# A graph network's first gather round: POOL waits for messages five groups back, and for no landings

## What was changed

Ahead of each group of the first round POOL no longer waits until the group before has landed. The wait for messages, which was for the group two back, is for the group five back. The function `rows_landed` goes. The other rounds are as they were.

```diff
 NEAR = 2
+AHEAD = 5
...
-            def rows_landed(g):
-                pool.wait_ge(r_land[g % NS], (g // NS + 1) * (16 * TPG))
-
...
             for g in range(NG):
-                if g >= NEAR:
-                    pool.wait_ge(s_msg[(g - NEAR) % 2], (g - NEAR) // 2 + 2)
-                if g:
-                    rows_landed(g - 1)
+                if g >= AHEAD:
+                    pool.wait_ge(s_msg[(g - AHEAD) % 2], (g - AHEAD) // 2 + 2)
                 gather_group(g, xw_rows, srci, slots)
```

## The computation

```python
def _L0_gnn_ref(x, edge_index, edge_attr, W, edge_w, b):
    src, dst = (edge_index[0], edge_index[1])
    xw = x @ W
    ew = edge_attr @ edge_w
    msg = xw[src] * ew
    out = jax.ops.segment_sum(msg, dst, num_segments=x.shape[0])
    return out + b
...
x = _layernorm(x + _L0_gnn_ref(x, edge_index, edge_attr_16, L0_gnn_W, L0_gnn_edge_w, L0_gnn_b), axis=-1)
x = _layernorm(x + _L1_gnn_ref(x, edge_weight, edge_type_8, src, dst, L1_gnn_weight, L1_gnn_bias), axis=-1)
x = _layernorm(x + _L2_gnn_ref(...), axis=-1)
x = _layernorm(x + _L3_gnn_ref(...), axis=-1)
```

## Baseline

| | |
|---|---|
| time, median of 3 runs | 5223.94 us (5223.72 to 5233.0) |
| the profiled execution's own time | 5221.52 us |
| its span in the profile | 5219.6 us |
| first gather round, from POOL's first gather to the end of its last | 82 to 1355 us |
| second gather round | 1412 to 2437 us |
| busy in the whole span: PE, DVE, ACT, POOL | 68%, 45%, 25%, 48% |

### One profiled run, no edit

How to read it: one execution, slowest core, us unless ns; L and a number is a source line. 1 busy time by engine, 2 the same in 40 slices (tenths; PEclk the granted TensorE clock), 3 DMA queues, 4 the chain that set the end, 5 groups by cost and what they waited for, 6 DMA issues and landing times. The chain is left out here.

```text
span 5219.6 us, 66479 instructions
## 1 busy us (share of the span) xinstructions
PE 3551.5 (68%) x22480; PEld 2311.7 (44%) x22480; DVE 2338.9 (45%) x5012; ACT 1325.8 (25%) x3052; POOL 2503.3 (48%) x2412
## 2 busy tenths in 40 slices
PE   3777777777676766665333333336777999999997
PEld 3444444444344544444222222226774555555554
DVE  6444444444355656554455454446773131121303
ACT  1122222222222222222334334434663010000101
POOL 3666666666477777775777777771110000000001
PEclk7888888898788888888555555557998999999998
DMA  3223333333233333332666666666776767867674
GB/s 91 83 85 104 108 96 95 109 105 99 91 91 100 93 98 102 98 103 85 170 193 186 185 189 190 186 190 217 248 245 230 305 226 302 306 232 304 221 304 156
DMA packets 509160, 863.94 MB, mean 166 GB/s; under 512 B 111675, under 2 KB 284775, under 8 KB 508868
## 3 DMA queue, kind: packets, MB, share of 16 engines
q1 hardware_dynamic: 345136, 545.24, 29.7%
q0 software_dynamic: 90496, 189.62, 14.4%
q10 hardware_dynamic: 73236, 125.49, 6.4%
HBM read 632.93 MB, written 227.18 MB: 165 GB/s over the span
## 5 line engine op out<-in xcount | busy, mean ns | idle before, releaser
L731 POOL DMA_INDIRECT big<-xw_rows,srci x784 | 804.4, 1026 | 538.0 <-DMA big<-xw_rows,srci 235.8
L1596 PE MATMUL psS<-big,xsb 128*128 128x448 f16 x2744 | 971.7, 354 | 16.3 <-issue 8.5
L1596 PE MATMUL psA<-big,xsb 128*128 128x448 f16 x2744 | 971.6, 354 | 0.0
L763 POOL DMA_INDIRECT big<-axt_rows,srci x784 | 801.5, 1022 | 264.4 <-issue 233.6
L731 POOL DMA_INDIRECT big<-ht_rows,reli x784 | 786.2, 1003 | 277.7 <-issue 229.8
L1340 PE MATMUL psS<-big 128*128 128x128 f32 x3136 | 529.7, 340 | 318.6 <-DMA big<-ht_rows,reli 314.9
L1340 PEld LDWEIGHTS psS<-big 128*128 128x128 f32 x3136 | 502.7, 252 | 403.2 <-DMA big<-ht_rows,reli 352.2
L1476 PE MATMUL ps<-identh,xsb 128*128 128x128 bf16 x784 | 101.5, 311 | 598.6 <-DVE xsb L2082 598.6
L1401 PE MATMUL ps<-xsb,attrT 128*128 128x512 f32 x392 | 287.1, 873 | 288.7 <-DVE big L1909 288.3
L796 POOL DMA_DIRECT2D x_rows<-y x12 | 11.3, 946 | 961.4 <-DVE y L2339 943.7
L2296 DVE SCALAR_TENSOR_TENSOR acc<-psS,invs,acc 128x448 f32 x56 | 38.3, 684 | 914.5 <-PE psA L1596 914.5
(11 more groups left out here) (273 smaller groups left out, 5008.7 us busy)
## 6 DMA issues: line engine op xcount, KB each, us to landing
big<-A_rows SPq DMA_DIRECT2D x112, 2744.0 KB, 13.8
A_rows<-xsb ACTq DMA_DIRECT2D x196, 416.0 KB, 2.6
xg_rows<-big SPq DMA_DIRECT2D x98, 512.0 KB, 3.9
big<-xg_rows SPq DMA_DIRECT2D x98, 512.0 KB, 3.7
marks_rows<-big SPq DMA_DIRECT2D x98, 354.0 KB
big<-marks_rows SPq DMA_DIRECT2D x98, 354.0 KB, 4.5
big<-srcq_list SPq DMA_DIRECT2D x98, 256.0 KB
ht_rows<-big ACTq DMA_DIRECT2D x28, 512.0 KB, 2.8
```

The source lines that it names most:

```text
L731: pool.indirect_dma_start(ring[g % len(ring)][:, j * D:(j + 1) * D], None, table[:, :], bass.IndirectOffsetOnAxis(ap=lists[:, g * TPG + j: ...
L763: pool.indirect_dma_start(wide[g % NS][:, j, :], None, axt_rows[:, :], bass.IndirectOffsetOnAxis(ap=srci[:, g * TPG + j:g * TPG + j + 1], ...
L1596: m = pe.matmul(sums, xs[:, t, k, :], Aring[:, r, :, t, :], start=(t == 0), stop=(t == NB - 1))
```

## Measured

New time over old: 0.9514, so faster.

The changed kernel takes 4971.95 us, median of 4 runs (4962.57 to 4974.9). The kernel before took 5223.83 us beside it. The ratio is 0.9514, 95% interval 0.9502 to 0.9525: 252 us less, 4.9%. The forecast was 4998 us, from 4970 to 5070.

What follows compares the result with a forecast made beforehand. The prediction took POOL's stream of gathers to set the first round's pace, with 1026 us left once landing waits go. 5224 - 236 (landing waits) + 10 (losses at TensorE and the round's ends) gave about 4998 us, range 4970 to 5070.

Steps and rivals of the forecast that it cites:

- The change takes the 235.8 us of landing waits out of POOL's own stream: First gather round: POOL's 235.8 us of waits for the group before to land go, 2.5 us a group.
- What is left is POOL's 1026 us: First gather round without landing waits: POOL's gathers, 804.4 us, plus gaps, 221.7 us, remain; 10.5 us a group.
- It can only give more: POOL's message wait, first round: five groups back releases earlier than two back; no size was given.
- The estimate that some 10 us are lost to TensorE and at the ends of the round: First round: some 10 of the 235.8 us are lost to TensorE keeping up and at the round's ends.
- the feared way to no gain: First round: TensorE's serial chain loses clock, needs 13 us a group; time stays about 5224 us; chance 0.04 within 0.2%.
- the gathers' own 804.4 us: First round: the gathers alone cost POOL 804.4 us, counted within the 1026 us left after the change.

## Review

### Why the gain was larger than predicted

The cause of the gain is the landing wait in POOL's stream. POOL issues 98 groups of eight gathers, and before each group it stood until the group ahead had landed, 235.8 us in all. With that wait taken out and nothing else, the kernel took 4983.0 us where the kernel before took 5228.1 beside it; with the wait kept and only the lead of POOL over the messages raised from two groups to five, 5219.5 us; with five groups of lead and the wait kept but moved one group back, where the rows have long landed, 4975.2 us. The changed kernel's first round fell from 1273 to 1019 us, and its time from 5223.8 to 4972.0 us.

Point by point:

- "The change takes the 235.8 us of landing waits out of POOL's own stream": right. In the changed kernel POOL waits for no landing.
- "What is left is POOL's 1026 us", 804.4 us of gathers and 221.7 us of gaps: this step failed. It took both for fixed. The gathers cost 779.9 us, 24.5 less, and the gaps 238.6 us, 16.9 more. The first gather of each group now shows the gap of 0.30 us that the landing wait had swallowed, 96 gaps more and 29 us; against it, ten gaps of 1.3 us and one of 2.6 us are gone, for a reason that was not looked for.
- "It can only give more", said of the wait for messages and then put at nothing in the sum: right in kind, but a wait of 10.1 us near 120 us went too. With the landing wait gone and the lead left at two groups it was 12.2 us and the time 4983 us, 11 us above the change.
- The estimate that some 10 us are lost to TensorE and at the ends of the round: not so. After its first gather POOL never waited again. TensorE had been taken at 942 us busy; in the shorter round it was busy 842 us for the same work, at a mean granted clock of 0.95 where it had 0.87. That goes against the feared way to no gain, a TensorE that loses clock as it fills up.

The sum by what was measured: -235.8 - 24.5 - 10.1 + 16.9 = -253.5 us of POOL's stream, against -254 us of the round and -251.9 us of the time. The forecast had -236 + 10 = -226. The point lay 26 us too high, and the range's lower end at 4970 us was where the likely time should have stood. That the miss was no larger is in part luck: the gaps, also taken as fixed, went 16.9 us the other way.

The term that was mis-sized is thus the gathers' own 804.4 us. They were long because of the landing wait. A gather that starts while VectorE runs a TENSOR_TENSOR (an operation on two tensors) with both inputs in SBUF, the chip's main buffer, and none in PSUM, where TensorE's results lie, stands still until that instruction ends: in nearly every case it ended 0.8 us after VectorE did. The landing released POOL and VectorE together, so in 69 of the 98 groups the second gather met the same instruction, which makes the one-hot matrices for the sums, at the same point, and mostly took 1.41 us and not 0.94. With nine gathers at other places that were held there too, this cost 40.0 us. Without the landing wait the two drift apart, the gathers meet the one-hots nearer their end, and the meetings cost 18.7 us: 21.3 of the 24.5 us. The proof is an edit that only moves one input of that TENSOR_TENSOR to PSUM: the kernel before then took 5181.6 us where it took 5219.1 without it (its gathers 765.0 us), and the changed one 4947.6 us (760.8 us). Between these two the gathers' cost differs by 4.2 us and not 24.5, and the change is worth 234 us, 18 us less than with the meetings in. The landing wait as their cause shows in the two runs with half of the change each: the gathers of the round cost 801.9 us where only the lead was raised, and 779.6 us where only the landing wait went.

The page "SBUF — State Buffer" of the Trainium skill, section "Who interferes with whom", says that a VectorE instruction with two SBUF inputs contends with a GpSimd instruction that reads SBUF, over a shared read interface, and infers that making the descriptors of a DMA is not held by it. The trace agrees with the first: gathers that began inside such an instruction were held, with 0.8 us still to go when VectorE ended, and none was held with one input in PSUM. Read as a rule for gathers, the inference would have left them free, and there the measurement decides; yet 89 of 95 gathers that were under way when the one-hots began took 0.96 us or less, so it is the start of a gather that is held. Whether that is the reading of its row numbers (`srci`) or something else, no run here shows.

### What to carry to other kernels

A wait for the landing of the transfer just issued puts what is left of its latency, here 2.5 us a group, into the stream of the engine that issues; put it where the buffer is used again, or one group later, where it measured 3.1 us in the whole round. Before the cost of an instruction is taken as fixed in a sum, compare its usual duration with its mean: 0.944 against 1.026 us said here that some 63 us of "busy" time were not usual work, 40 of them waiting on the one-hots, and what runs beside the slow ones tells what they wait for. Where POOL's gathers set the pace, try one input of VectorE's long TENSOR_TENSOR in PSUM: here it gave 38 us before the change and some 20 us after it.

### What the runs showed of the hardware

- A gather of 128 rows of 512 bytes takes POOL 0.944 us and 0.30 us to the next; if it is issued inside a TENSOR_TENSOR of two SBUF inputs, it ends 0.8 us after that does, or after its own 0.944 us where that is later. A gather already under way when the one-hots began was not held by them. Two such instructions of 2.8 and 2.3 us per group took the 784 gathers from 804 to 1061 us and the kernel from 5228 to 5496 us. A TENSOR_TENSOR of the same length with one input in PSUM held none.
- A train of TENSOR_SCALAR without gaps between them can hold a gather to the end of the train: 2.61 us, though each of the ten instructions takes under 0.3 us. With the one-hots made by TENSOR_SCALAR in the kernel before, 318 gathers behind the set-up started inside a train, the eight or the ten behind them; twenty lost 38.7 us, and the other 298 lost 5.0 us together. Why the few are held and the others not was not settled.
- TensorE's mean granted clock, over stretches at 1.00 (2.4 GHz) and at 0.50 (1.2 GHz), was 0.87 in the first round of the kernel before and 0.95 in that of the changed one, and its busy time fell from 942 to 842 us for the same work. An example from the trace: in the kernel before TensorE was busy 0.10 us from 616 to 620 us, while VectorE waited for rows, and ran at 0.50 from 620 to 624 us; in the changed kernel it was busy 55 of the 60 us from 600 to 660 us, at 1.00 throughout.
